# Attention probabilities times values on TensorE: two half bursts per key tile, spread between the score pairs, become one burst of 512 columns

## The chip, the cores and the metric

The program runs on one core of one Trainium2 chip. The metric is device time in microseconds (us) for one execution of the whole program. TensorE runs the matrix products, VectorE (DVE in the rows) and ScalarE (ACT) read the products out of the accumulation memory (PSUM, eight banks of 512 fp32 columns), GpSimd (POOL) does small side work, and SyncE (SP) issues the transfers. The engines run their own instruction streams in order and meet at semaphores.

## The reference, cut to what matters

Two sequences of 512 tokens, 128 features, 16 heads of 8 features. One block with four attentions (two dense: `grid` with a bias of minus the distance, `sem` without a bias; two local ones, `reg` and `ent`), a gated fusion, a feed-forward layer, then a block of linear attention. The change lies in the two dense attentions:

```python
scores = jnp.einsum('bqhd,bkhd->bhqk', q, k) / np.sqrt(dh) + bias
a = jax.nn.softmax(scores, axis=-1)
o = jnp.einsum('bhqk,bkhd->bqhd', a, v).reshape(b, s, dm)
```

## The kernel before, in words

The dense attention is cut into 16 steps; a step is one sequence, one type (even steps `grid`, odd steps `sem`) and four heads. In each step every head has four tiles of 128 queries and four of 128 keys. Two kinds of score tiles of 128x512 are made on TensorE:

- `score(step, r)` (L1085, r = 0 to 15): queries on the partitions. VectorE takes the row maximum of each (`row_max`, L694). These run two steps ahead and go round three banks: the product of tile r waits until the row maximum of tile r - 3 is done.
- `score_t(step, kt, h)` (L1108): keys on the partitions, with the row maxima already in the contraction. ScalarE takes the exponential of each into `a_buf` (L522). These run one key tile ahead and go round three other banks in the same way.

In even steps two small products per tile (`score_diag` L1094, `score_t_diag` L1117) add the bias on the diagonal. `score_pair(n, kt, j)` issues one tile of each kind, for the two row halves of the array; a step has 16 pairs, four to each key tile `kt`.

`weighted(step, kt, half)` (L1132) multiplies the exponentials of one key tile with the values: four heads, one in each group of 32 output partitions, into bank 6, over all four key tiles of a step. A half takes 256 of the 512 query columns. It runs one key tile behind (`weighted_behind`). In front of the first half of a key tile TensorE waits until the exponentials are there and, for `kt` 0, until ScalarE has copied bank 6 of the step before into `oev` (`o_evac`, L513).

The order of TensorE's work is written out by hand in `step(n)`: pair 0, pair 1, first half, pair 2, pair 3, second half; at `kt` 1 the first half stands behind pair 2. At `kt` 2 `o_back` (L1145, four transposes) stands behind pair 0. At the end of `kt` 0 `max_t` (L1156, four transposes of the next step's row maxima) stands behind the second half. ScalarE copies what `max_t` makes (`max_evac`, L446), in its stream right behind `o_evac`, which follows the exponentials of `kt` 1; SyncE then moves it into the operands of `score_t` of the next step (`max_rows`, L248). VectorE does two small operations for `o_back`'s result (L701, L709) behind the row maxima 10 and 11 of a step.

A pair is called pr below by the number r = 4 kt + j of its row maximum, so p2 of a step is its third pair, and the two kinds of steps are told apart as even and odd.

Of the kernel before, what the change touches and what calls it, by code (L numbers as in the profile page):

```python
# [12 lines left out]
B, S, D = 2, 512, 128  # L13
T = B * S
NT = T // P
QT = S // P
# [15 lines left out]
STEPS = 2 * B * NG  # L32
VW = 32
WARM = 15
WARM_S = 8
A_BUFS = 3
# [16 lines left out]
def program(nc, x, pk_a, pk_b, pk_c, rows, cst_bf, stk_c, out):  # L53
    ctx = ExitStack()
    with ctx:
        def sb(name, shape, dt=F32):
            return ctx.enter_context(nc.sbuf_tensor(name, shape, dt))

        def sem(name):
            return ctx.enter_context(nc.semaphore(name))  # L60
# [15 lines left out]
        vb = sb("vb", [P, 4, QT, G, VW])  # L76
# [26 lines left out]
        a_buf = parts_mem[:, :, :, :, :].rearrange("p a b c d -> p (a b c d)").bitcast(F32) \  # L103
# [52 lines left out]
        def bank(i):  # L156


            return ps[:, i, :]
# [27 lines left out]
        sm = {n: sem(n) for n in names}  # L187
        load_done = [sem(f"load_done{u}") for u in range(4)]
        v_done = [sem(f"v_done{u}") for u in range(4)]
# [438 lines left out]
        def _(dve):  # L628
# [140 lines left out]
            def gate_logits(k):  # L769

                g, g3 = gate[:, k], gate_3[:, k]
                b0, _, b3 = OUT_BANKS[k]
                dve.wait_ge(sm["p_mm"], 2 * (k + 1))
                first3 = ps[:, b0:b0 + 2, 0:3 * OW].rearrange("p j (i c) -> p j c i", i=3)
                fourth = bank(b3)[:, 0:2 * OW].rearrange("p (j c) -> p j c", j=2)
                dve.tensor_reduce(g, first3[:, :, D:OW, :], AX.X, ALU.add)
                link(dve.tensor_tensor(g3, fourth[:, :, D:OW], rw[:, R_FB:R_FB + 4].unsqueeze(1).broadcast_to([P, 2, 4]),
                                       ALU.add))
                link(dve.tensor_tensor(g, g, g3, ALU.add))
                link(dve.tensor_reduce(gate_r[:, k, 0], g, AX.X, ALU.max))  # L780
                dve.tensor_tensor(g, g, gate_r[:, k, 0].unsqueeze(2).broadcast_to([P, 2, 4]), ALU.subtract) \
                    .then_inc(sm["logits"], 1)
# [196 lines left out]
        def _(pe):  # L979
# [4 lines left out]
            for _ in range(WARM):  # L984
                ins = pe.matmul(bank(0), parts_mem[:, 0, 0, 0, 0:P], parts_mem[:, 0, 0, 0, :], start=True, stop=True)  # L985
# [3 lines left out]
            for j in range(6):  # L989
                ins = pe.matmul(bank(2)[:, 2 * j:2 * j + 2], pa[:, A_W + P * j:A_W + P * (j + 1)], sil[:, 2, :],  # L990
                                start=True, stop=True)
# [84 lines left out]
            def score(step, r):  # L1076

                u, half, q, pair = step % 4, r % 2, r // G, r % G // 2
                at = HALF * half
                dst = bank(s_bank(step, r))  # L1080
                if step >= 2:
                    pe.wait_ge(sm["s_max"], 16 * step + r + 1 - (2 if 16 * (step - 2) + r < 2 else 3))
                elif half == 0 and 16 * step + r >= 4:
                    pe.wait_ge(sm["s_max"], 16 * step + r - 2)
                ins = pe.matmul(dst, stk[at:at + MROW, u, 1, pair, P * q:P * (q + 1)], stk[at:at + MROW, u, 0, pair, :],  # L1085
                                start=True, stop=u % 2 == 1)
                if u % 2 == 1:
                    ins.then_inc(sm["s_ready"], 1)

            def score_diag(step, r, f):  # L1090

                half, q = r % 2, r // G
                if step % 2 == 0:
                    ins = pe.matmul(bank(s_bank(step, r))[:, P * q:P * (q + 1)],  # L1094
                                    ident_h(half, f), diag_h(half, f),
                                    start=False, stop=f == 1)
                    if f == 1:
                        ins.then_inc(sm["s_ready"], 1)
# [20 lines left out]
                    if f == 1:  # L1119
                        ins.then_inc(sm["st_ready"], 1)  # L1120

            def weighted(step, kt, half):

                u = step % 4
                if half == 0:
                    pe.wait_ge(sm["st_free"], 16 * step + 4 * kt + 4)
                    if kt == 0:
                        pe.wait_ge(v_done[u], step // 4 + 1)
                        pe.wait_ge(sm["o_evac"], step + 1)
                q = slice(S // 2 * half, S // 2 * (half + 1))  # L1130
                for h in range(G):
                    ins = pe.matmul(bank(6)[VW * h:VW * (h + 1), q], vb[:, u, kt, h, :],  # L1132
                                    a_buf[:, (4 * step + kt) % A_BUFS, h, q], start=kt == 0 and half == 0, stop=kt == QT - 1 and half == 1)
                if half == 1:
                    ins.then_inc(sm["a_free"], 1)

            def o_back(n):

                if n + 1 < STEPS:
                    pe.wait_ge(sm["mt_evac"], n + 2)  # L1140
                else:
                    pe.wait_ge(sm["o_norm"], n)
                pe.wait_ge(sm["o_evac"], n + 1)
                for q in range(QT):
                    ins = pe.transpose(bank(7)[:, P * q:P * (q + 1)], oev[:, P * q:P * (q + 1)], ident)  # L1145
                ins.then_inc(sm["ot_ready"], 1)

            def max_t(step):

                pe.wait_ge(sm["m_split"], step + 1)  # L1150
                if step >= 2:
                    pe.wait_ge(sm["o_norm"], step - 1)
                elif step == 1:
                    pe.wait_ge(sm["mt_evac"], 1)
                for q in range(QT):
                    ins = pe.transpose(bank(7)[0:PARTS * G, HALF * q:HALF * (q + 1)].bitcast(BF16),  # L1156
                                       mprt[:, step % 2, q].rearrange("p h c -> p (h c)"), ident_b)
                ins.then_inc(sm["mt_ready"], 1)
# [68 lines left out]
            def score_pair(n, kt, j):  # L1227

                s, t = (n + 2, 4 * kt + j), (n, kt + 1, HEADS[j])
                if kt == QT - 1:  # L1230
                    t = (n + 1, 0, HEADS[j])
                    if n + 1 < STEPS and j % 2 == 0:
                        pe.wait_ge(m_done[(n + 1) % 4][j // 2], 32 * ((n + 1) // 4 + 1))
                ahead, more = n + 2 < STEPS, t[0] < STEPS
                if ahead:
                    score(*s)
                if more:
                    score_t(*t)
                for f in range(2):
                    if ahead:  # L1240
                        score_diag(*s, f)
                    if more:
                        score_t_diag(*t, f)
                r = 4 * kt + j
                if n == STEPS - 2 and r in T_AT:
                    out_t(T_AT.index(r))
                elif n == STEPS - 1 and r in O_AT:
                    out_product(O_AT.index(r))

            def weighted_behind(n, kt, half):  # L1250

                if kt > 0:
                    weighted(n, kt - 1, half)
                elif n > 0:
                    weighted(n - 1, QT - 1, half)

            def step(n):

                for kt in range(QT):
                    if kt == 0 and n + 2 < STEPS:  # L1260
                        pe.wait_ge(load_done[(n + 2) % 4], LOADS * ((n + 2) // 4 + 1))
                    score_pair(n, kt, 0)
                    if kt == 2:
                        o_back(n)
                    score_pair(n, kt, 1)
                    if kt == 1:
                        score_pair(n, kt, 2)
                    weighted_behind(n, kt, 0)
                    if kt != 1:
                        score_pair(n, kt, 2)  # L1270
                    score_pair(n, kt, 3)
                    weighted_behind(n, kt, 1)
                    if kt == 0 and n + 1 < STEPS:
                        max_t(n + 1)

            for n in range(STEPS):
                step(n)
            for half in range(2):
                weighted(STEPS - 1, QT - 1, half)


            def h_products(b, f):
# [85 lines left out]
            for q in range(QT):  # L1368
                ins = pe.transpose(bank(7)[:, P * q:P * (q + 1)], oev[:, P * q:P * (q + 1)], ident)
# [129 lines left out]
```

## Time and profile before

| | |
|---|---|
| time, median of 3 runs | 307.79 us (307.66 to 308.36) |
| time of the profiled execution | 308.09 us |
| its span, first to last instruction | 306.3 us |
| outside the span | 1.8 us |
| mean granted TensorE clock | 0.994 |
| TensorE matrix products busy | 287.1 us (94%) |
| VectorE busy | 241.9 us (79%) |
| ScalarE busy | 194.5 us (63%) |

The span is what the trace shows, the time is what is compared. A busy share is a mean over stages; the dense attention lies between about 52 and 233 us, and a stretch of it is read for itself. Products on TensorE overlap one another, so a row's duration is the latency of one product, and what it holds up is read from one start to the next.

### The profile page before, as it was taken

What the parts mean: (1) busy time and instruction counts of PE and PEld (TensorE: products, weight loads), DVE (VectorE), ACT (ScalarE), POOL (GpSimd) and SP (SyncE); (2) the same over time, 40 slices, a digit from 0 to 9 for tenths busy, and PEclk for the clock granted to TensorE, in tenths of its full rate; (3) what the DMA queues carried; (4) which work ended last, traced back from release to release, by engine and by line L of the source; (5) the groups of instructions that cost most, each with busy time, mean ns of one, the idle gap of its engine ahead of it and who ended that gap; (6) DMA issues with size and microseconds to landing.
All of it is one profiled execution on the core that took longest, in us unless ns stands there. A gap on an engine that the chain in (4) does not pass through costs nothing.

```text
span 306.3 us, 7067 instructions
## 1 busy us (share of the span) xinstructions
PE 287.1 (94%) x2763; PEld 150.6 (49%) x2763; DVE 241.9 (79%) x539; ACT 194.5 (63%) x373; POOL 86.0 (28%) x137
## 2 busy tenths in 40 slices
PE   8889998989999999999989999999998899996794
PEld 3456754533433434434434434434446766575583
DVE  3575787789899999899899899895306699688973
ACT  1386434978888898898888898889682321331401
POOL 4125111019677131051561961013000101303110
PEclk9799999999999999999999999999999999999999
DMA  7786973811201110220110110100000000000001
GB/s 246 176 283 191 351 241 109 264 47 56 54 5 52 56 35 22 55 54 3 53 55 3 55 54 6 52 4 0 3 0 2 0 3 0 1 0 2 0 16 55
DMA packets 17949, 20.41 MB, mean 67 GB/s; under 512 B 1942, under 2 KB 16858, under 8 KB 17502
## 3 DMA queue, kind: packets, MB, share of 16 engines
q1 hardware_dynamic: 17916, 19.96, 21.9%
q8 instruction: 22, 0.36, 0.5%
q14 instruction: 11, 0.09, 0.1%
HBM read 10.84 MB, written 6.82 MB: 58 GB/s over the span
## 4 chain that ended last, share of the span: by engine, by line
PE 70%; DVE 12%; ACT 8%; SPq 4%; issue 3%; DMA 2%; POOL 1%; POOLq 0%; DVEq 0%; ACTq 0%
PE ps L1132 20%; PE ps L1085 14%; PE ps L1108 6%; PE ps L1036 5%; ACT parts L522 4%; PE ps L1145 3%; PE ps L1094 3%; SPq L263 2%; PE ps L1117 2%; PE ps L1288 2%; PE ps L985 2%; PE ps L1223 2%; PE ps L1019 2%; DMA stk<-mrow 2%; DVE kv L632 2%
## 5 line engine op out<-in xcount | busy, mean ns | idle before, releaser
L694 DVE TENSOR_REDUCE mneg<-ps 128x1 f32<-128x512 f32 x256 | 159.8, 680 | 19.5 <-PE ps L1094 16.8
L522 ACT ACTIVATE parts<-ps 128x512 f32<-128x512 f32 x256 | 137.5, 592 | 27.5 <-PE ps L1117 15.0
L1108 PE MATMUL ps<-stk 63*128 63x512 bf16 x256 | 87.3, 384 | 1.2 <-ACT kv L502 0.7
L1085 PE MATMUL ps<-stk 60*128 60x512 bf16 x256 | 83.8, 383 | 3.3 <-DMA stk<-mrow 1.3
L1132 PE MATMUL ps<-parts,vb 128*32 128x256 f32 x1024 | 81.0, 391 | 0.2 <-ACT oev L513 0.2
L1085 PEld LDWEIGHTS ps<-stk 60*128 60x128 bf16 x256 | 21.1, 93 | 57.2 <-issue 27.1
L1117 PE MATMUL ps<-cb 64*128 64x128 bf16 x256 | 33.5, 216 | 0.0
L1094 PE MATMUL ps<-cb 64*128 64x128 bf16 x256 | 32.1, 216 | 0.0
L342 POOL CAST mprt<-mneg 128x16 bf16<-128x16 f32 x16 | 3.4, 212 | 102.0 <-DVE mneg L694 80.9
L1132 PEld LDWEIGHTS ps<-parts,vb 128*32 128x32 f32 x1024 | 20.6, 108 | 21.8 <-issue 9.7
L1108 PEld LDWEIGHTS ps<-stk 63*128 63x128 bf16 x256 | 22.4, 93 | 8.9 <-ACT parts L522 4.9
L1117 PEld LDWEIGHTS ps<-cb 64*128 64x128 bf16 x256 | 23.0, 95 | 7.5
L1094 PEld LDWEIGHTS ps<-cb 64*128 64x128 bf16 x256 | 21.6, 95 | 9.1
L306 POOL TENSOR_SCALAR rstd<-mv 128x4 f32<-128x4 f32 x8 | 1.8, 228 | 80.3 <-DVE mv L808 74.3
L1036 PE MATMUL ps<-wb,nx 128*128 128x256 f32 x64 | 17.2, 399 | 0.0
L1043 PE MATMUL ps<-cb 128*128 128x256 bf16 x128 | 15.9, 273 | 0.7 <-ACT kv L592 0.7
L1288 PE MATMUL ps<-kv,wc 128*128 128x512 f32 x32 | 14.8, 599 | 0.0
L1043 PEld LDWEIGHTS ps<-cb 128*128 128x128 bf16 x128 | 12.7, 100 | 2.8 <-ACT kv L592 0.9
L1036 PEld LDWEIGHTS ps<-wb,nx 128*128 128x128 f32 x64 | 11.2, 189 | 3.2 <-issue 1.4
L364 POOL TENSOR_TENSOR prod<-kv,ql 128x1024 f32<-128x1024 f32 x5 | 11.7, 2361 | 0.0
L513 ACT ACTIVATE oev<-ps 128x512 f32<-128x512 f32 x17 | 10.4, 613 | 1.2 <-PE ps L1132 1.2
L1019 PE MATMUL ps<-nx,wb 128*128 128x512 f32 x16 | 9.0, 715 | 2.2 <-ACT nx L457 2.2
(155 smaller groups left out, 362.9 us busy)
## 6 DMA issues: line engine op xcount, KB each, us to landing
kv<-kv SPq DMA_DIRECT2D x2, 896.0 KB
stk<-qk_gk SPq DMA_DIRECT2D x16, 96.0 KB, 2.3
stk<-qk_gq SPq DMA_DIRECT2D x16, 96.0 KB, 2.3
stk<-qk_sk SPq DMA_DIRECT2D x16, 96.0 KB, 2.3
stk<-qk_sq SPq DMA_DIRECT2D x16, 96.0 KB, 2.3
stk<-mrow SPq DMA_DIRECT2D x64, 3.0 KB
wc<-pk_c SPq DMA_DIRECT2D x1, 1024.0 KB, 6.0
qk_gk<-parts SPq DMA_DIRECT2D x2, 384.0 KB, 3.7
```

The lines of the kernel that those rows point to most:

```text
L364: ins = gp.tensor_tensor(pv[:, n], kv[:, n, 0], ql[:, 0 if n < 3 else 1], ALU.mult)
L522: act.activation(a_buf[:, (4 * n + kt) % A_BUFS, h, :], bank(st_bank(n, kt, pos)), ACT.Exp) \
L694: dve.tensor_reduce(mneg[:, step % 2, r:r + 1], bank(s_bank(step, r)), AX.X, ALU.max, negate=True) \
L1019: pe.matmul(bank(4 + n), wb[:, P * n:P * (n + 1)], nxb[:, b, :], start=True, stop=True).then_inc(sm["qk_mm"], 1)
L1036: ins = pe.matmul(dst[:, 256 * half:256 * (half + 1)], side[:, t // QT, P * (t % QT):P * (t % QT + 1)], wb[:, c:c + 256], start=True, stop ...
L1043: pe.matmul(bank(bk)[:, 0:2 * P], ident_b, cb[:, 0:2 * P], start=True, stop=True)
L1085: ins = pe.matmul(dst, stk[at:at + MROW, u, 1, pair, P * q:P * (q + 1)], stk[at:at + MROW, u, 0, pair, :], start=True, stop=u % 2 == 1)
L1094: ins = pe.matmul(bank(s_bank(step, r))[:, P * q:P * (q + 1)], ident_h(half, f), diag_h(half, f), start=False, stop=f == 1)
L1108: ins = pe.matmul(bank(st_bank(step, kt, pos)), stk[at:at + MROW + PARTS, u, 0, pair, P * kt:P * (kt + 1)], stk[at:at + MROW + PARTS, u, 1 ...
L1117: ins = pe.matmul(bank(st_bank(step, kt, HEADS.index(h)))[:, P * kt:P * (kt + 1)], ident_h(half, f), diag_h(half, f), start=False, stop=f ...
L1132: ins = pe.matmul(bank(6)[VW * h:VW * (h + 1), q], vb[:, u, kt, h, :], a_buf[:, (4 * step + kt) % A_BUFS, h, q], start=kt == 0 and half == ...
L1288: pe.matmul(bank(2 + 2 * (n % 2) + k), wc[:, w + P * f:w + P * (f + 1)], nT[:, b, :], start=True, stop=True).then_inc(sm["h_mm"], 1)
```

## The change

`weighted` loses its argument `half`. All 512 columns of a key tile are multiplied in one burst of four products in place of two bursts of four products with 256 columns each, and the burst stands where the first half stood: behind pair 1, at `kt` 1 behind pair 2. Nothing stands where the second half stood. The waits in front of the first half and the signal behind the second (`a_free`) now frame the one burst. The last key tile of the last step, which had its two halves back to back, has one burst too.

```diff
-            def weighted(step, kt, half):
+            def weighted(step, kt):
                 u = step % 4
-                if half == 0:
-                    pe.wait_ge(sm["st_free"], 16 * step + 4 * kt + 4)
-                    if kt == 0:
-                        pe.wait_ge(v_done[u], step // 4 + 1)
-                        pe.wait_ge(sm["o_evac"], step + 1)
-                q = slice(S // 2 * half, S // 2 * (half + 1))
+                pe.wait_ge(sm["st_free"], 16 * step + 4 * kt + 4)
+                if kt == 0:
+                    pe.wait_ge(v_done[u], step // 4 + 1)
+                    pe.wait_ge(sm["o_evac"], step + 1)
                 for h in range(G):
-                    ins = pe.matmul(bank(6)[VW * h:VW * (h + 1), q], vb[:, u, kt, h, :],
-                                    a_buf[:, (4 * step + kt) % A_BUFS, h, q], start=kt == 0 and half == 0, stop=kt == QT - 1 and half == 1)
-                if half == 1:
-                    ins.then_inc(sm["a_free"], 1)
+                    ins = pe.matmul(bank(6)[VW * h:VW * (h + 1), :], vb[:, u, kt, h, :],
+                                    a_buf[:, (4 * step + kt) % A_BUFS, h, :], start=kt == 0, stop=kt == QT - 1)
+                ins.then_inc(sm["a_free"], 1)
...
                     if kt == 1:
                         score_pair(n, kt, 2)
-                    weighted_behind(n, kt, 0)
+                    weighted_behind(n, kt)
                     if kt != 1:
                         score_pair(n, kt, 2)
                     score_pair(n, kt, 3)
-                    weighted_behind(n, kt, 1)
                     if kt == 0 and n + 1 < STEPS:
                         max_t(n + 1)
...
-            for half in range(2):
-                weighted(STEPS - 1, QT - 1, half)
+            weighted(STEPS - 1, QT - 1)
```

## Rows read from the trace of the kernel before

**Rows 1.** Busy time by engine from p2 to p2: an even, an odd step.
```profile
core 0: us, PE busy (x) PEld busy (x) DVE busy (x) ACT busy (x) POOL busy (x), PEclk, DMA share, GB/s
100.15:111.28 11.13, 11.13 (x156) 5.00 (x153) 10.49 (x20) 9.34 (x19) 0.95 (x5) 1.00 0.14 39
111.28:121.98 10.70, 10.61 (x124) 4.14 (x120) 10.28 (x20) 9.88 (x21) 3.00 (x8) 1.00 0.17 40
```

**Rows 2.** The chain that ended last, shares by engine, whole span.
```profile
PE 70%; DVE 12%; ACT 8%; SPq 4%; issue 3%; DMA 2%; POOL 1%; POOLq 0%; DVEq 0%; ACTq 0%
```

**Rows 3.** Timeline of TensorE, even step, p10 to p12 (start, duration).
```profile
106.39 0.39 PE L1085 MATMUL ps<-stk 60*128 60x512 bf16 x1
...
106.73 0.38 PE L1085 MATMUL ps<-stk 60*128 60x512 bf16 x1
...
107.15 0.64 PE L1132 MATMUL ps<-parts,vb 128*32 128x256 f32 x8
107.72 0.39 PE L1085 MATMUL ps<-stk 60*128 60x512 bf16 x1
```

**Rows 4.** Timeline of TensorE, odd step, from behind p3 to p11.
```profile
111.88 0.64 PE L1132 MATMUL ps<-parts,vb 128*32 128x256 f32 x8
112.34 0.39 PE L1156 MATMUL ps<-cb,mprt 128*12 128x128 bf16 x4
112.66 0.39 PE L1085 MATMUL ps<-stk 60*128 60x512 bf16 x1
...
113.36 0.39 PE L1108 MATMUL ps<-stk 63*128 63x512 bf16 x1
...
115.17 0.39 PE L1085 MATMUL ps<-stk 60*128 60x512 bf16 x1
...
116.08 0.39 PE L1085 MATMUL ps<-stk 60*128 60x512 bf16 x1
...
116.97 0.39 PE L1085 MATMUL ps<-stk 60*128 60x512 bf16 x1
...
117.20 0.38 PE L1085 MATMUL ps<-stk 60*128 60x512 bf16 x1
117.51 0.64 PE L1132 MATMUL ps<-parts,vb 128*32 128x256 f32 x8
```

**Rows 5.** Timeline of VectorE, the same two steps.
```profile
106.93 0.69 DVE L694 TENSOR_REDUCE mneg<-ps 128x1 f32<-128x512 f32 x1 [0.31 <-PE ps L1094]
...
108.43 7.86 DVE L694 TENSOR_REDUCE mneg<-ps 128x1 f32<-128x512 f32 x13
...
112.62 1.28 DVE L694 TENSOR_REDUCE mneg<-ps 128x1 f32<-128x512 f32 x2
...
116.51 0.69 DVE L694 TENSOR_REDUCE mneg<-ps 128x1 f32<-128x512 f32 x1 [0.22 <-PE ps L1085]
```

**Rows 6.** Timeline of ScalarE, the same odd step and the even one behind.
```profile
116.54 0.60 ACT L522 ACTIVATE parts<-ps 128x512 f32<-128x512 f32 x1 [0.25 <-PE ps L1108]
...
124.00 0.57 ACT L446 ACTIVATE mrow<-ps 12x512 bf16<-12x512 bf16 x1
124.48 2.00 ACT L522 ACTIVATE parts<-ps 128x512 f32<-128x512 f32 x4
```

**Rows 7.** The chain in order of time, end of step 15.
```profile
230.93 2.29 PE ps L1132 x40
```

**Rows 8.** The chain in order of time, feed-forward stage.
```profile
266.58 3.44 PE ps L1288 x8
```

**Rows 9.** Timeline of TensorE in step 9, p6 to behind p7.
```profile
157.36 0.64 PE L1132 MATMUL ps<-parts,vb 128*32 128x256 f32 x8
159.24 0.39 PE L1085 MATMUL ps<-stk 60*128 60x512 bf16 x1 [1.25 <-DVE mneg L694]
...
159.56 0.64 PE L1132 MATMUL ps<-parts,vb 128*32 128x256 f32 x8
```

**Rows 10.** Timeline of SyncE's queue, `max_rows` in an odd step.
```profile
114.36 2.74 SPq L248 DMA_DIRECT2D stk<-mrow  x4
```

More of the change, by code:

```diff
@@ L1248, in score_pair, with weighted_behind @@
                     out_product(O_AT.index(r))
-            def weighted_behind(n, kt, half):
+            def weighted_behind(n, kt):
                 if kt > 0:
-                    weighted(n, kt - 1, half)
+                    weighted(n, kt - 1)
                 elif n > 0:
-                    weighted(n - 1, QT - 1, half)
+                    weighted(n - 1, QT - 1)
             def step(n):
```

## The prediction, as it was put on record

> **What bounds the kernel now.** I read first the windows of one even and one odd step [rows 1]. In the even step TensorE is busy for all of 11.13 us, in the odd one for 10.61 of 10.70; VectorE follows with 10.49 and 10.28, ScalarE with 9.34 and 9.88. The chain that ended last says the same of the whole span: 70% TensorE [rows 2]. So a saving on TensorE counts, but there is less than 1 us per step until VectorE is the bound. The timelines give the pieces, from one start to the next.
>
> TensorE [rows 3, 4]: a pair takes 0.34 us in an even step (106.39 to 106.73), 0.23 in an odd one (116.97 to 117.20). From the last pair to a burst it is 0.42 (106.73 to 107.15) and 0.31 (117.20 to 117.51), so going into the burst costs 0.08. An isolated half burst takes 0.57 until the next pair starts (107.15 to 107.72).
>
> VectorE [rows 5]: 13 row maxima in a row take 7.86, one lasts 0.69, so the pitch is (7.86 - 0.69)/12 = 0.60. Row maxima 10 and 11 with their two small operations take 108.43 - 106.93 = 1.50, 0.30 more than two pitches. A full step is then at least 16 x 0.598 + 0.30 = 9.87.
>
> The two meet in the ring of three banks. Out: in the even step the row maximum of p10 starts 0.54 behind its pair (106.39 to 106.93), in the odd step that of p9 0.43 behind it (116.08 to 116.51). Back: p6 of the odd step starts 0.74 behind the start of row maximum 3 (112.62 to 113.36), whose bank it needs; I use 0.73, and it can't be under the 0.69 that a row maximum lasts. ScalarE's ring is shorter: 0.46 out (116.08 to 116.54), about 0.63 back (an exponential lasts 0.60), pitch (2.00 - 0.60)/3 = 0.47 [rows 6].
>
> Last, TensorE does not go round a waiting product. In step 9, p7 waits 1.25 for a bank; the second half burst behind it has no wait of its own, and its first half had run at 157.36, yet it starts at 159.56, behind the pair [rows 9]. The Trainium skill ("TensorE: Matmul & The Clock Gate", Part 3, The mechanism) says so too: products start and end in program order. By that rule the sum below stands; if a burst could fill a pair's wait, the faster rival's time would be right. The trace agrees, with 1.25 us of idle TensorE.
>
> **What the change removes.** Five half bursts back to back at the end take 2.29 [rows 7]; the last is like an isolated one, so a following one costs (2.29 - 0.57)/4 = 0.43. No row shows 512 columns in four column groups. I take 0.57 + 0.43 = 1.00 for the burst: a half burst has 8 passes, two on each column group, and a lone pass of 512 fp32 columns takes 3.44/8 = 0.43 in the feed-forward stage [rows 8]; two such waves and the 0.14 of the way out are 1.00. Bounds: 0.99 below, and 2 x 0.57 = 1.14 if the longer passes shared the array no better than two isolated halves.
>
> The skill has a figure against it: the same page (Part 3, Measured speedup vs the span model) gives three column tiles of 512 columns only 2.38 times the speed of one after the other. As an estimate by that page, a wave would take 0.43 x 3/2.38 = 0.54, the burst 1.22, and the time would be some 11 us above mine; the measured 0.43 for eight passes of 256, thus 0.215 for four at once, half a lone pass of 512, disagrees, and I go by it.
>
> Per step, p2 to p2, and without waits: the second halves of `kt` 1, 2 and 3 go, 3 x (0.57 + 0.08) = 1.95. At `kt` 0 the second half covers the way into `max_t`: burst to `max_t` 0.46 and `max_t` to p4 0.32 [rows 4]; alone `max_t` pays the 0.08 itself, so only 0.45 goes. Four bursts grow by 0.43, +1.72. Sum: -0.68 per step. The products' weight loads halve too; they lie inside the bursts' own starts and are counted there.
>
> **What it adds: waits on the ring.** Two half bursts per key tile left two pairs (once three, once one) between bursts; now four pairs follow one another (five at `kt` 0, three at `kt` 1), and then VectorE gets nothing for 1.00 + 0.42. With the first pair behind a burst at 0, its row maximum starts at 0.54 if VectorE has run dry, and the fourth pair can't start before 0.54 + 0.73 = 1.27, where it would at 1.02 (odd: 1.16 in place of 0.69). The burst is queued behind that pair, and VectorE waits for the pairs behind the burst. I walk a step by these numbers, p2 at 0.
>
> Even: row maximum 2 starts at 0.54, row maximum 3 at 1.14; p4 1.08, p5 1.42, p6 waits 0.11 for bank 3, to 1.87. Burst 2.29, p7 3.29, p8 3.63, p9 4.65 (`o_back` adds 0.68, as from 115.17 to 116.08 less a pair [rows 4]). Burst 5.07, p10 6.07, its row maximum 6.61, p13 6.61 + 0.73 = 7.34, 0.25 late. Burst 7.76, p14 8.76; row maxima 12, 13 and 14 at 8.11, 8.71 and 9.31; p0 9.44; p1 9.31 + 0.73 = 10.04. Burst 10.35, p2 11.35: **+0.22** on 11.13 [rows 1].
>
> Odd, with VectorE a little behind at the start: p4 0.86, p5 1.16 and p6 1.76, late by 0.07 and 0.37. Burst 2.07, p7 3.07. ScalarE's two copies (pitch 0.48, 124.00 to 124.48 [rows 6]) stand in front of exponential 8, and so p8 starts at 3.46, 0.16 late. p9 4.37, burst 4.68, p10 5.68, row maximum 10 at 6.11, p13 6.84. Burst 7.15, p14 8.15, row maximum 14 at 8.81 (VectorE is behind), p1 9.54. Burst 9.96, p2 10.96: **+0.26** on 10.70.
>
> So the 0.68 saved come back as 0.9 in the even steps; in the odd ones, where 0.3 of waits are there already, as about 1.2 of waits in all.
>
> **The sum.** Steps 2 to 12, the six even ones: 6 x 0.22 = 1.3. Odd steps 1 to 11: 6 x 0.26 = 1.6. Step 13: nothing runs ahead in its last two pairs, 0.36 of waits go: -0.1. In step 0 the first key tiles end in a wait for a transfer; its last takes 0.43 - 0.65 + 0.43 and 0.46 of waits at p0 and p1: +0.7. Steps 14 and 15 have no row maxima; fully they would save 2 x 0.68 = 1.4, but ScalarE's ring holds them: I take -0.8, between 0 and -1.4. Sum +2.7: 308.1 (the profiled execution) becomes 310.8, and 307.8 (the median, 0.3 lower) becomes **310.5 us**.
>
> Costed at nothing: `a_free` comes about 1 us earlier, so the loads and GpSimd's spreading of the values start earlier; both had time. On SyncE's queue `max_rows` stands behind the loads, which then end before `max_evac` does, so it starts with `max_evac`'s end, about 2.55 of an odd step, and p12 wants its first two pieces at 6.14: 3.59 later. Before, 114.36 to 118.08 (117.51 + 0.57) = 3.72 sufficed [rows 4, 10]. Cover gone, it costs at most 0.13 x 7 = 0.9.
>
> **The rivals.** *Faster:* the ring's waits hide inside the burst, and each step saves its 0.68 until VectorE's 9.87 binds: even -0.68, odd -0.83. Six and seven steps: -4.1 - 5.8, and -0.8 at the end: 297. For it: TensorE is busy throughout in even steps, VectorE has 0.6 idle. Against it: the 0.74 at 113.36 and the order at 159.24. It decides if the way back were below about 0.5 us.
>
> *No difference:* the way back is 0.69 where VectorE had run dry. That takes 0.04 from three waits in each of 13 steps, -1.6, and steps 14 and 15 give their full 1.4: 308.
>
> *Slower by more:* the burst takes 1.14, as two isolated halves: +0.14 on 52 bursts, +7.3, or late `max_rows`, +0.9: 312 to 318. For it: no row has this form. Against it: the 0.43.
>
> **How the numbers follow.** Chances: the forecast (309 to 313) 0.70, faster 0.12, no difference 0.08, slower by more 0.10. A measurement of this kernel tells about 0.2% (0.6 us) from no change. The range goes from 307.0, below which the faster rival lies, to 314.5, which takes in the late `max_rows` and a burst up to 1.06: about 0.8 of the chance. Faster 0.12, same 0.08, slower 0.80.
>
> **What the profile after would show.** Half the products on the line of `weighted`, 128x512, and from a burst's start to the next pair 1.00. TensorE busy for less of a step, idle in front of the fourth pair behind a burst, released by the row maximum. VectorE idle 0.3 to 0.8 behind bursts. `o_back` to `o_back` over two steps 22.3 in place of 21.8. I am wrong if the burst takes much over 1.0, if a pair starts under 0.69 behind the row maximum it waits for, or if TensorE shows no new idle time.

## The result: slower by 1.4%

Median before 307.87 us (307.66 to 308.36, four runs), after **311.94 us** (310.55 to 312.24, four runs); ratio 1.014, 95% interval 1.0106 to 1.0174. That is +4.1 us where +2.7 (310.5 us) was forecast; 311.94 lies inside the range. The profiled execution of the changed kernel took 312.24 us.

The page of the changed kernel: span, busy times, the chain that ended last by engine, and three of the costliest groups (busy, mean ns | idle time in front, and what ended most of it):

```profile
span 310.4 us, 6043 instructions
...
PE 285.6 (92%) x2251; PEld 140.6 (45%) x2251; DVE 242.4 (78%) x539; ACT 190.8 (61%) x373; POOL 85.3 (27%) x137
...
PE 57%; DVE 28%; SPq 4%; ACT 4%; issue 3%; DMA 3%; POOL 1%; POOLq 0%; DVEq 0%; ACTq 0%
...
L694 DVE TENSOR_REDUCE mneg<-ps 128x1 f32<-128x512 f32 x256 | 160.3, 679 | 24.7 <-PE ps L1094 19.6
...
L1085 PE MATMUL ps<-stk 60*128 60x512 bf16 x256 | 84.7, 386 | 8.5 <-DVE mneg L694 4.3
...
L1130 PE MATMUL ps<-parts,vb 128*32 128x512 f32 x512 | 68.9, 611 | 0.3 <-ACT oev L513 0.2
```

VectorE's share of the chain has gone from 12% to 28% and TensorE's from 70% [rows 2] to 57%, with VectorE's busy time as it was (241.9 before). No engine has more work; two engines now wait for each other. The bursts (L1130; `weighted` stood at L1132) wait for almost nothing. The idle time has grown in front of the score products (L1085), where 4.3 of 8.5 us are ended by a row maximum, and in front of the row maxima (L694), where most is ended by a product. The same two groups on the page of the kernel before:

```profile
L694 DVE TENSOR_REDUCE mneg<-ps 128x1 f32<-128x512 f32 x256 | 159.8, 680 | 19.5 <-PE ps L1094 16.8
...
L1085 PE MATMUL ps<-stk 60*128 60x512 bf16 x256 | 83.8, 383 | 3.3 <-DMA stk<-mrow 1.3
```

Windows of the changed kernel, p2 to p2 of an odd and of an even step (columns as in [rows 1]):

```profile
67.87:78.88 11.01, 10.52 (x94) 3.48 (x90) 10.28 (x19) 9.12 (x18) 8.12 (x9) 1.00 0.14 39
78.88:90.29 11.41, 11.11 (x124) 4.41 (x121) 10.14 (x19) 9.13 (x18) 9.06 (x9) 1.00 0.12 36
```

Against [rows 1] the even step is 0.28 longer and the odd one 0.31. TensorE, idle for 0 and 0.09 us of a step before, now idles for 0.30 and 0.49. The waits are longer than this idle time, since the products in front of a wait still count as busy; they are read below from one start to the next.

TensorE's timeline in that even step, the first bursts and some of the pairs:

```profile
80.76 0.39 PE L1085 MATMUL ps<-stk 60*128 60x512 bf16 x1
...
81.19 1.06 PE L1130 MATMUL ps<-parts,vb 128*32 128x512 f32 x8
82.19 0.39 PE L1085 MATMUL ps<-stk 60*128 60x512 bf16 x1
...
83.97 1.06 PE L1130 MATMUL ps<-parts,vb 128*32 128x512 f32 x8
84.97 0.39 PE L1085 MATMUL ps<-stk 60*128 60x512 bf16 x1
...
86.26 0.39 PE L1085 MATMUL ps<-stk 60*128 60x512 bf16 x1
...
86.69 1.07 PE L1130 MATMUL ps<-parts,vb 128*32 128x512 f32 x8
```

VectorE's timeline in the same stretch:

```profile
82.72 2.05 DVE L694 TENSOR_REDUCE mneg<-ps 128x1 f32<-128x512 f32 x3 [0.23 <-PE ps L1094]
85.51 0.69 DVE L694 TENSOR_REDUCE mneg<-ps 128x1 f32<-128x512 f32 x1 [0.74 <-PE ps L1094]
```

A burst takes 1.00 until the next pair starts (81.19 to 82.19, 83.97 to 84.97). Behind the second one VectorE runs dry for 0.74. Then the round trip of a bank shows: p10 starts at 84.97, its row maximum at 85.51 (0.54 out), and p13 (86.26), which needs that bank, 0.75 behind it. Three pairs of 0.34 would have brought p13 at 85.99; it is 0.27 late (only 0.12 of that shows as idle time), and the burst is queued behind it. `o_back` to `o_back` over steps 4 to 6 takes 22.42 (105.47 to 127.89; before, 104.80 to 126.63 = 21.83). The difference of +0.59 per two steps is the measure that the experiments use.

### The profile page after: what moved, and what is told of

Read it like the earlier page. It is cut to its first block, busy times and chain, and to the rows that moved or that the text cites. A ratio compares the mean times of both kernels' runs of the same rounds, so it can differ in the third digit from the quotient of the medians.

```text
span 310.4 us, 6043 instructions
## 1 busy us (share of the span) xinstructions
PE 285.6 (92%) x2251; PEld 140.6 (45%) x2251; DVE 242.4 (78%) x539; ACT 190.8 (61%) x373; POOL 85.3 (27%) x137
## 4 chain that ended last, share of the span: by engine, by line
PE 57%; DVE 28%; SPq 4%; ACT 4%; issue 3%; DMA 3%; POOL 1%; POOLq 0%; DVEq 0%; ACTq 0%
PE ps L1130 15%; DVE mneg L694 14%; PE ps L1085 13%; PE ps L1036 5%; PE ps L1108 4%; PE ps L1142 3%; SPq L263 2%; PE ps L1094 2%; DVE x_sb L799 2%; PE ps L1283 2%; DVE kv L632 2%; DMA stk<-mrow 2%; PE ps L1117 2%; PE ps L1019 2%; PE ps L1220 1%
## 5 line engine op out<-in xcount | busy, mean ns | idle before, releaser
L694 DVE TENSOR_REDUCE mneg<-ps 128x1 f32<-128x512 f32 x256 | 160.3, 679 | 24.7 <-PE ps L1094 19.6
L522 ACT ACTIVATE parts<-ps 128x512 f32<-128x512 f32 x256 | 133.5, 593 | 37.9 <-PE ps L1117 19.1
L1085 PE MATMUL ps<-stk 60*128 60x512 bf16 x256 | 84.7, 386 | 8.5 <-DVE mneg L694 4.3
L1108 PE MATMUL ps<-stk 63*128 63x512 bf16 x256 | 88.4, 386 | 2.3 <-ACT parts L522 1.4
L1130 PE MATMUL ps<-parts,vb 128*32 128x512 f32 x512 | 68.9, 611 | 0.3 <-ACT oev L513 0.2
L1085 PEld LDWEIGHTS ps<-stk 60*128 60x128 bf16 x256 | 20.6, 93 | 77.2 <-DVE mneg L694 54.3
L1117 PE MATMUL ps<-cb 64*128 64x128 bf16 x256 | 33.7, 215 | 0.0
L1094 PE MATMUL ps<-cb 64*128 64x128 bf16 x256 | 32.9, 217 | 0.0
L1108 PEld LDWEIGHTS ps<-stk 63*128 63x128 bf16 x256 | 22.0, 93 | 12.9 <-ACT parts L522 9.2
L1117 PEld LDWEIGHTS ps<-cb 64*128 64x128 bf16 x256 | 23.2, 95 | 8.4
L1094 PEld LDWEIGHTS ps<-cb 64*128 64x128 bf16 x256 | 22.2, 96 | 10.2 <-issue 0.5
L1130 PEld LDWEIGHTS ps<-parts,vb 128*32 128x32 f32 x512 | 10.4, 108 | 11.0 <-issue 5.2
L1142 PE MATMUL ps<-pa,oev 128*128 128x128 f32 x64 | 10.5, 286 | 0.0
```

The lines of the kernel that those rows point to most:

```text
L522: act.activation(a_buf[:, (4 * n + kt) % A_BUFS, h, :], bank(st_bank(n, kt, pos)), ACT.Exp) \
L694: dve.tensor_reduce(mneg[:, step % 2, r:r + 1], bank(s_bank(step, r)), AX.X, ALU.max, negate=True) \
L1108: ins = pe.matmul(bank(st_bank(step, kt, pos)), stk[at:at + MROW + PARTS, u, 0, pair, P * kt:P * (kt + 1)], stk[at:at + MROW + PARTS, u, 1 ...
L1117: ins = pe.matmul(bank(st_bank(step, kt, HEADS.index(h)))[:, P * kt:P * (kt + 1)], ident_h(half, f), diag_h(half, f), start=False, stop=f ...
L1130: ins = pe.matmul(bank(6)[VW * h:VW * (h + 1), :], vb[:, u, kt, h, :], a_buf[:, (4 * step + kt) % A_BUFS, h, :], start=kt == 0, stop=kt == ...
```

## The experiments

Two theories stand against each other. By the first, the forecast's, the bursts themselves are cheaper, but runs of four pairs between them are longer than the ring of three banks, and the round trip comes to light. By the second something in the burst's own form or in late operands costs the time.

**Place or form** (`e1_halves_together`). The kernel before, with the second half burst moved right behind the first, so that two bursts of 256 columns stand where the one of 512 stands:

```diff
                     weighted_behind(n, kt, 0)
+                    weighted_behind(n, kt, 1)
                     if kt != 1:
                         score_pair(n, kt, 2)
                     score_pair(n, kt, 3)
-                    weighted_behind(n, kt, 1)
```

> The two half bursts of 256 columns, unchanged in form, stand back to back where the one burst of 512 stands. Ring theory (the place of the burst costs: four pairs in a row must wait for row maximum of the first): 0.57 + 0.43 = 1.00 us per key tile, the same waits in front of the fourth pair, two steps in 22.4 us as after the change, time 310 to 312.5. Form theory (512 columns in four column groups are dearer than two halves, or load or read something more slowly): the halves bring the old time back, 307 to 308.5, two steps in 21.8.

Measured: 312.27 us (311.96 to 314.36), ratio 1.0177 (1.012 to 1.0235), not to be told from the change itself (1.0106 to 1.0174). TensorE's timeline of this kernel:

```profile
66.41 1.07 PE L1132 MATMUL ps<-parts,vb 128*32 128x256 f32 x16
67.42 0.39 PE L1085 MATMUL ps<-stk 60*128 60x512 bf16 x1
```

The two halves together take 1.01, as the one burst does, and two steps take 22.45 (116.22 to 138.67). So the form of the product neither saves nor costs anything that can be told here; the loss comes with the place.

**Both rings shortened** (`e2_short_both_before`, `e3_short_both_after`). The same cut in the order of before and in that of after: the row maximum reads every second column, the exponentials the first 256.

```diff
-   dve.tensor_reduce(mneg[...], bank(s_bank(step, r)), AX.X, ...
+   dve.tensor_reduce(mneg[...], bank(s_bank(step, r))[:, ::2], AX.X, ...
-   act.activation(a_buf[..., h, :], bank(st_bank(n, kt, pos)), ACT.Exp)
+   act.activation(a_buf[..., h, 0:S // 2], bank(st_bank(n, kt, pos))[:, 0:S // 2], ACT.Exp)
```

> Control, on the order of before. The row maxima read every second of the 512 columns (the maximum of half the scores), the exponentials are made for the first 256 of 512 query columns and the rest of the buffer stays as it is; all products on TensorE are left as they are. Both theories: TensorE sets the pace, even step about 11.1, odd step 10.4 (its 0.3 of waits gone), two steps 21.5.

> The same two cuts (row maxima over every second column, exponentials for the first 256 query columns) on the order of after. Ring theory: with the way back at about 0.45 us in place of 0.73 the fourth pair no longer waits in even steps and little in odd ones, so the 0.68 us per step that TensorE is spared come out: two steps in 20.2 to 20.6, 0.9 to 1.4 less than the control, 6 to 10 us over the whole run. If the loss lay on TensorE itself (the burst's form, the weight loads, the way into max_t) or in late transfers, two steps would stay at or above the control's 21.5.

Measured, one execution each: 304.22 in the order of before, 299.12 in that of after. Two steps take 21.36 (115.24 to 136.60) and 20.69 (112.54 to 133.23). With short reads the merged burst is the faster one, by 0.67 per two steps, so its gain is real and it is the rings that take it away. But 0.67 is half of the 1.36 (2 x 0.68) forecast as the saving without waits, and less than the 0.9 to 1.4 expected of this run. The short order of after, in an even step:

```profile
104.46 0.39 PE L1085 MATMUL ps<-stk 60*128 60x512 bf16 x1
...
105.48 0.39 PE L1085 MATMUL ps<-stk 60*128 60x512 bf16 x1
105.91 1.07 PE L1130 MATMUL ps<-parts,vb 128*32 128x512 f32 x8
```

p10 to p13 is 1.02 now, three pairs of 0.34 with no wait. The step takes 10.75 from p2 to p2 (98.50 to 109.25; the short order of before 11.13, 100.26 to 111.39), not 11.13 - 0.68 = 10.45. Two places hold 0.34, all of the missing 0.30: p12 to p13 takes 0.34, where it took 0.23 with a half burst in front of p12 (107.83 to 108.06 in the short order of before), and p0 to p1 takes 0.46 (107.47 to 107.93) in place of 0.23. The odd step saves 0.28 (9.94 for 10.22).

**One ring shortened** (`e5_short_max_before`, `e6_short_max_after`). Only the row maximum is cut, as above.

> Control, on the order of before: only the row maxima read every second column, the exponentials are whole. TensorE sets the pace as in the run with both cuts: two steps in 21.3 to 21.5.

> The order of after with row maxima over every second column and whole exponentials: only VectorE's ring is shortened. Both rings bind (ScalarE's way out and back is 0.57 + 0.63 in even, 0.46 + 0.63 in odd steps, nearly as long as VectorE's): the fourth pair then waits for ScalarE, two steps in 21.1 to 21.5, about the control's time. Only VectorE's ring binds, as the sum of the prediction had it outside p8: two steps in 20.7, as with both cuts.

Measured, one execution each: 306.14 and 310.1; two steps 21.72 (115.20 to 136.92) and 21.87 (117.92 to 139.79), both longer than expected. The merged order is still 0.15 slower per two steps, so VectorE's ring is not the only one that binds. TensorE's timeline in it, and then ScalarE's:

```profile
88.33 0.39 PE L1085 MATMUL ps<-stk 60*128 60x512 bf16 x1
88.53 0.39 PE L1108 MATMUL ps<-stk 63*128 63x512 bf16 x1
88.85 1.07 PE L1130 MATMUL ps<-parts,vb 128*32 128x512 f32 x8
```

```profile
87.88 2.06 ACT L522 ACTIVATE parts<-ps 128x512 f32<-128x512 f32 x4 [0.83 <-PE ps L1117]
```

p10 started at 87.31, and p13's score product comes without a wait at 88.33. Its other half (L1108) comes 0.20 later: the exponential that frees its bank started at 87.88 (0.57 out), and the product follows 0.65 behind it. Right behind VectorE's ring lies ScalarE's, nearly as tight. Per two steps the merged order stands at +0.59 with both rings whole, +0.15 with VectorE's short, -0.67 with both short. ScalarE's ring was not shortened by itself, so what it would hold alone is not shown.

**The burst where it fits, and where it doesn't** (`e7_burst_kt12`, `e8_burst_kt03`). The first keeps the half bursts at `kt` 0 and 3 where they were and makes one burst of 512 columns at `kt` 1 (behind pair 2) and at `kt` 2 (behind pair 3). There `o_back` stands between the pairs anyway, and, with `o_back` counted as a break, no run of pairs is longer than three.

```diff
-                    if kt == 1:
+                    if kt in (1, 2):
                         score_pair(n, kt, 2)
-                    weighted_behind(n, kt, 0)
-                    if kt != 1:
+                    if kt == 2:
+                        score_pair(n, kt, 3)
+                    weighted_behind(n, kt, None if kt in (1, 2) else 0)
+                    if kt in (0, 3):
                         score_pair(n, kt, 2)
-                    score_pair(n, kt, 3)
-                    weighted_behind(n, kt, 1)
+                    if kt != 2:
+                        score_pair(n, kt, 3)
+                    if kt in (0, 3):
+                        weighted_behind(n, kt, 1)
```

(`None` is all 512 columns.) The second is the complement: one burst at `kt` 0 and 3, at the places of the change, and half bursts at `kt` 1 and 2.

> One burst of 512 columns at key tiles 1 and 2 alone, two half bursts as before at 0 and 3; at key tile 1 it stands behind p6, at key tile 2 behind p11, so that between the bursts p7, p8, o_back, p9, p10, p11 follow one another and no run of four pairs lies between two bursts without o_back in it. Ring theory, walked with the rows of before: the even step's row maximum of p0 comes 0.38 earlier than before and the odd step's p10 some 0.4, two steps in 21.0 to 21.3 in place of 21.8, time 302 to 305. If a burst of 512 columns costs wherever it stands: two steps over 21.8, time 308 or more.

> The complement: one burst at key tiles 0 and 3, where after has it, half bursts as before at 1 and 2. Ring theory: the run p14, p15, p0, p1 between two bursts stays, and max_t pays its own way; the even step walks out at 11.45 in place of 11.13, two steps in 22.2 to 22.5, time 311 to 312.5, nearly the whole loss of the change. If each merged burst costs the same wherever it stands: half the loss, 309.5 to 310.2.

Measured: **299.46 us** (298.43 to 302.28), ratio 0.9787 (0.9742 to 0.9831), for the first, better than expected; 315.44 (315.31 to 317.02), ratio 1.029 (1.026 to 1.032), for the second and worse than expected: both lie outside the ranges of the ring theory (302 to 305 and 311 to 312.5), on the side to which it pointed. Two steps of the first kernel by windows, from one `o_back` to the second behind it, then some of its TensorE and VectorE timelines:

```profile
79.88:100.64 20.76, 20.71 (x244) 8.42 (x240) 20.66 (x39) 18.55 (x37) 14.67 (x16) 1.00 0.14 41
100.64:121.48 20.84, 20.79 (x245) 8.42 (x241) 20.33 (x37) 18.98 (x38) 3.98 (x12) 1.00 0.14 41
```

```profile
79.88 0.66 PE L1145 MATMUL ps<-pa,oev 128*128 128x128 f32 x4
...
81.56 1.06 PE L1132 MATMUL ps<-parts,vb 128*32 128x512 f32 x8
82.56 0.39 PE L1085 MATMUL ps<-stk 60*128 60x512 bf16 x1
```

```profile
83.11 9.18 DVE L694 TENSOR_REDUCE mneg<-ps 128x1 f32<-128x512 f32 x15
```

Two steps take 20.76 and 20.84 in place of 21.83, TensorE is busy for all but 0.05 of them, VectorE for 20.33 to 20.66: the two are in balance, and VectorE goes through 15 row maxima without a gap. So VectorE's work is not what sets the 22.42 of the change: the same work fits into 20.8 here. From step 1's `o_back` to step 13's it is 126.18 (69.15 to 195.33; before 71.81 to 204.13 = 132.32), -6.1, and -0.9 in the two steps behind (21.50; before 22.42). In the second kernel two steps take 22.82 (116.82 to 139.64): the runs of four and five pairs are still there, and the half burst at `kt` 1 adds a wait of its own, on ScalarE, whose timeline is:

```profile
79.56 0.60 ACT L513 ACTIVATE oev<-ps 128x512 f32<-128x512 f32 x1
80.04 0.57 ACT L446 ACTIVATE mrow<-ps 12x512 bf16<-12x512 bf16 x1
80.52 2.00 ACT L522 ACTIVATE parts<-ps 128x512 f32<-128x512 f32 x4
```

p7 starts at 80.91 but one of its banks is freed by the first of these exponentials, behind two copies, and the next half burst starts at 81.57, 0.66 behind p7, where it took 0.43 before (103.36 to 103.79).

**The clock in step 0** (`e4_after_warm`, `e9_after_again`, `e10_after_warm_again`, `e11_kt12_again`, `e12_kt12_warm`). In the profiled execution after, step 0 to step 1 (`o_back` to `o_back`) took 14.47, before 12.06, and the granted clock fell there. Windows of the changed kernel:

```profile
61.00:62.00 1.00, 0.00 (x0) 0.00 (x0) 0.34 (x2) 0.00 (x0) 0.00 (x0) 1.00 0.01 4
62.00:63.00 1.00, 0.92 (x8) 0.51 (x8) 0.24 (x1) 0.39 (x1) 0.00 (x0) 0.65 0.00 0
63.00:64.00 1.00, 1.00 (x11) 0.20 (x8) 1.00 (x2) 0.78 (x2) 0.00 (x0) 0.50 0.00 0
64.00:65.00 1.00, 1.00 (x10) 0.05 (x4) 0.05 (x1) 0.00 (x0) 0.00 (x0) 0.50 0.00 0
```

The third column from the end is TensorE's granted clock; 0.50 is its level of 1.2 GHz. A burst in this stretch took 1.93 in place of 1.07. TensorE had waited for `max_rows` just before:

```profile
62.08 0.43 PE L1085 MATMUL ps<-stk 60*128 60x512 bf16 x1 [2.03 <-DMA stk<-mrow]
```

At the same place it had waited 1.29 before, and the clock had stayed at 1.00 from 60 to 70 us. The experiment gives TensorE products without use (`keep_warm`, which the kernel has) in that wait:

```diff
+                    if n == 0 and kt == QT - 1:
+                        pe.wait_ge(sm["s_max"], 16 * 2 + 4 * kt - 2)
+                        keep_warm(s_bank(2, 4 * kt), 16)
                     score_pair(n, kt, 0)
```

> After, with 16 bf16 products of 256 columns (1.7 us, into a score bank that is free and is overwritten next) put into the 2.0 us in which TensorE waits in step 0 for the row maxima's transfer. Clock theory: the low clock from 62 to 65.6 us (granted 0.50) that followed that idle time is not seen again, the loop starts about 1.2 us earlier against that wait's end, the median falls from 311.9 to about 310.6 and the runs lie closer together. If the low clock has nothing to do with the idle time: it shows up again in most runs, median 311.5 to 312.2.

> The changed kernel once more, beside the next one on the same chip. Both theories of the low clock: 1.013 to 1.018 of before; the low clock behind step 0's wait in most executions, a mean granted clock of 0.984 to 0.995.

> The changed kernel with 16 products in the wait of step 0, beside the changed kernel itself on the same chip. If the low clock of step 0 is part of what the change costs: about 1.2 us less than the changed kernel in the median. If what is won there is lost in the start-up, where the same clock falls at another place in other executions: the same median within 0.6 us, and a mean granted clock of 0.993 to 1.0.

The low clock was gone: step 0 to step 1 took 12.75 in e4, and 12.90 in e10 against 14.24 in e9 (the change itself once more, with the low clock), 1.34 less. The medians: 311.87 (311.03 to 312.62; ratio 1.0141, 1.0097 to 1.0185) in e4; on one chip 312.03 (310.98 to 314.14; 1.0153, 1.0112 to 1.0194) in e9 and 310.87 (310.55 to 312.31; 1.012, 1.0082 to 1.0157) in e10. The change stays slower without it. The medians do not agree on what it is worth: e10 lies 1.2 below e9, as expected, but e4 lies where it was expected if the clock had nothing to do with the wait (311.5 to 312.2). The rows show the cost in an execution, about 1.3; its share of the median stays open.

The same products in the faster kernel, again on one chip:

> The kernel with one burst at key tiles 1 and 2 alone, once more, as the neighbour of the next run on the same chip: 0.974 to 0.983 of before.

> The same with 16 bf16 products of 256 columns in the wait of step 0. If the low clock behind that wait costs what its rows say, about 1.2 us less than its neighbour in the median, as in the pair of after; if not, the same median within 0.6 us.

Measured: 299.87 (299.32 to 301.9; ratio 0.9776, 0.9735 to 0.9817) without and 299.68 (298.97 to 301.69; 0.9761, 0.9723 to 0.98) with them. They gain nothing there that can be told; the profiled execution without them (e11) had a granted clock of 1.00 throughout, although TensorE waited 2.15 at that place. The gain of 2.1 to 2.4% of the burst at `kt` 1 and 2 has come three times, once with these products.

## Why it was right, and where it was wrong

*Right: the burst.* 1.00 was taken, 1.00 measured. The estimate of 1.22, worked out from the Trainium skill ("TensorE: Matmul & The Clock Gate", Part 3, Measured speedup vs the span model), did not come: in this shape the four column groups work side by side, the second wave of four passes starting 0.45 behind the first (81.19 and 81.64). With it falls the rival of a burst at 1.14, and its other half, late `max_rows`, too. TensorE's waits in front of L1085 in the changed kernel, from 62 to 235 us (us in total, times, longest):

```profile
PE ps L1085 <- DVE mneg L694: 4.3, 17, 0.7
...
PE ps L1085 <- DMA stk<-mrow: 2.0, 1, 2.0
```

The one wait for the transfer is that of step 0; the others are the ring's.

*Right: the ring.* 0.54 out and 0.73 back were taken, 0.54 and 0.75 measured. The walk of the even step gave p6 1.87, p10 6.07, p13 7.34, p14 8.76, p1 10.04 and p2 11.35; measured 1.88, 6.09, 7.38, 8.81, 10.09 and 11.41. The odd one gave 10.96 and took 11.01; its first burst came 0.11 later than walked (2.18 for 2.07) and its third 0.17 (7.32 for 7.15), but p1, which the row maximum of p14 holds, only 0.03 (9.57 for 9.54). The *faster* rival's case, waits hidden inside the burst, would have needed a way back under 0.5; in this order e3 shows a gain with both rings cut, and e6 none with VectorE's alone. *No difference* had a way back of 0.69, where 0.75 was measured.

*The steps 1 to 12, a little low.* From p2 to p2, as the forecast counts, the six even steps took 68.59 in place of 66.82, +1.8 where 1.3 was forecast, and the six odd ones 67.12 in place of 65.51, +1.6 as forecast. Most steps of both kinds came out 0.05 to 0.06 above the walk. That the odd ones meet the forecast is luck: step 9, with its long wait, lost only 0.11 (12.09 for 11.98) where the others lost 0.30.

*Wrong: step 13.* -0.1 was forecast, because 0.36 of waits would go where nothing runs ahead any more: 10.96 - 0.36 = 10.60 against the 10.70 of the other odd steps. It took 10.93 (203.59 to 214.52) where it had taken 10.37 (199.92 to 210.30): **+0.6**. Two things failed. The step was already 0.33 shorter than the other odd ones before, and after the change only 0.08 of the waits go (10.93 for the 11.01 of the other odd steps). TensorE's and ScalarE's timelines of the changed kernel from the burst in front of p14 on:

```profile
211.90 0.60 PE L1108 MATMUL ps<-stk 63*128 63x512 bf16 x2
...
213.09 0.39 PE L1108 MATMUL ps<-stk 63*128 63x512 bf16 x1
```

```profile
212.44 2.06 ACT L522 ACTIVATE parts<-ps 128x512 f32<-128x512 f32 x4 [0.62 <-PE ps L1117]
```

The first product behind the burst starts at 211.90, its exponential at 212.44 (0.54 out), and the fourth product, p1's, which needs that bank, 0.65 behind it. Here ScalarE's ring holds the fourth product. The short runs bear this out, one execution each: with only the row maxima short step 13 loses as much (10.86 in e6, 10.25 in e5), with the exponentials short as well 0.04 (9.93 in e3, 9.89 in e2).

*Wrong in size: steps 14 and 15.* -0.8 was forecast, -0.2 came. Step 14 took 12.59 (214.52 to 227.10) where it had taken 12.27 (210.30 to 222.57), and step 15, to the end of its last burst, 10.12 (to 237.22) where it had taken 10.66 (to 233.22). The loss lies behind `o_back` of step 14. TensorE's and ScalarE's timelines there, of the changed kernel:

```profile
224.71 0.60 PE L1108 MATMUL ps<-stk 63*128 63x512 bf16 x3
225.79 0.39 PE L1108 MATMUL ps<-stk 63*128 63x512 bf16 x1 [0.47 <-ACT parts L522]
226.10 1.07 PE L1130 MATMUL ps<-parts,vb 128*32 128x512 f32 x8
227.10 0.60 PE L1108 MATMUL ps<-stk 63*128 63x512 bf16 x3
228.18 0.87 PE L1108 MATMUL ps<-stk 63*128 63x512 bf16 x2 [0.47 <-ACT parts L522]
```

```profile
222.75 2.06 ACT L522 ACTIVATE parts<-ps 128x512 f32<-128x512 f32 x4 [1.42 <-PE ps L1117]
225.13 2.06 ACT L522 ACTIVATE parts<-ps 128x512 f32<-128x512 f32 x4 [0.32 <-PE ps L1108]
227.53 1.08 ACT L522 ACTIVATE parts<-ps 128x512 f32<-128x512 f32 x2 [0.33 <-PE ps L1108]
```

Three products of L1108 have come and gone in 0.60, while ScalarE's exponentials stand (2.06 - 0.60)/3 = 0.49 apart. So ScalarE sets the pace, and behind each burst it now gets nothing for a third of a microsecond. Before, ScalarE went through eight exponentials without a gap at this place:

```profile
220.05 4.09 ACT L522 ACTIVATE parts<-ps 128x512 f32<-128x512 f32 x8 [0.46 <-PE ps L1108]
```

The prediction had seen that this ring holds here, but gave it only half of the saving instead of asking what ScalarE loses. It is not the whole story: with short exponentials step 14 was still 0.2 slower in the merged order (12.00 in e3, 11.76 in e2, one execution each). What that 0.2 is stays open.

*Wrong in size: the saving without waits.* 0.68 per step was worked out from bursts alone; in e3's even step it was 0.38, in its odd step 0.28. With a half burst in front of it p12 was followed by p13 0.23 later, with a pair in front 0.34 later, and p1 still waits there for the bank of p14. The walk had 0.34 for each of these pairs and so wasn't hurt by it; the faster rival was.

*Step 0.* +0.7 was forecast; the executions without the low clock (e4 and e10: 12.75 and 12.90 from `o_back` to `o_back`, in place of 12.06) give +0.7 and +0.8.

*What cancelled.* The forecast's own terms, as measured, make 0.7 + 1.8 + 1.6 + 0.6 - 0.2 = 4.5, where 2.7 was forecast. One pair of executions shows this sum whole: e4, without the low clock, reaches p2 of step 0 at 55.06, the kernel before at 55.03, and its span is 4.5 longer (310.8 for 306.3). The low clock of step 0, which no term of the forecast has, comes on top: e9 also starts at 55.06 and takes 1.5 more (312.3). In the profiled execution after, the start-up was about 2 shorter instead (p2 of step 0 at 52.88), at least in part because the clock fell in the one execution and not in the other (below), so that its span is longer by 4.1. That the median, too, is only 4.1 higher and stays so near the forecast is in part luck. And 0.2% (0.6 us) was too small a measure of what can be told: ten executions of the kernel before, beside e9, lie between 306.08 and 308.48.

## What to carry to other kernels

Where an engine runs in order and feeds two others through rings of buffers, as TensorE does here, a longer burst on it can cost what the rings can't bridge: before merging, compare the number of products between two bursts with the ring's depth, and the ring's round trip (out and back, 0.54 + 0.75 here) with the time of the products that fill it (3 x 0.34). Merging still pays where the run between bursts stays within the depth, or where another block splits it anyway: here two of four key tiles, worth 2.1 to 2.4%. And look for the second ring right behind the first, and at the stretches where another engine sets the pace.

## What the runs showed of the hardware

The granted clock fell to 0.50 behind TensorE's wait in step 0 when the wait was 1.78 (e1), 2.03 (the change), 2.14 (e9), 2.33 (e6), 2.43 (e2) and 3.26 us (e3) long, and stayed at 1.00 behind waits of 1.29 (before), 1.35 (e8), 1.42 (e5), 1.86 (e7) and 2.15 us (e11). So the length of the wait alone does not decide it. Before the dense attention, the same instructions take different times from execution to execution. Two groups of TensorE's timeline in the changed kernel's profiled execution, at a granted clock of 1.00:

```profile
1.17 4.92 PE L985 MATMUL ps<-parts 128*128 128x512 bf16 x15 [1.17 <-DVE parts L634]
...
9.04 3.67 PE L1019 MATMUL ps<-nx,wb 128*128 128x512 f32 x8 [1.13 <-ACT nx L457]
```

In the profiled execution before the same groups took 6.09 and 5.32, and in a second profiled execution of the changed kernel (e9) 6.29 and 5.37. For the second group the rows show the clock: it was 0.50 from 11 to 13 us in both, and 1.00 after. For the first they show 1.00 in all three, so why it took longer stays open. Since e9 is the changed kernel itself, the change has no part in it; but 2 us in a difference of 4 come and go with it, so stretches of the trace between two marks say more than two totals. Last, four column groups of 32 share TensorE with hardly a loss: in a burst of 512 columns the second wave of four passes starts 0.45 behind the first, where a lone pass takes 0.43 [rows 8].
